# Second norm of the projection's input: scale from the first norm's variance, rows scaled by ScalarE

## The diff under test

The second norm's statistics are no longer taken. GpSimd works out the variance of the normalized rows from the first norm's variance and inverse root, as `mv * rstd * rstd`, adds eps and takes the inverse root of that (`rstd2`). The mean of the normalized rows is taken as zero. ScalarE multiplies the rows by `rstd2` (four Identity activations of 128x256, with a zero column as the bias) right after the root of the lengths and ahead of the copies of the chunk before. VectorE keeps the first norm alone.

```diff
-    DVE_STEPS = 2 * LN_STEPS + 8 + KT
+    DVE_STEPS = LN_STEPS + 8 + KT
...
# VectorE
-            def second_norm(st, c):
-                dve.wait_ge(s_x0, c + 1)
-
-                dve.wait_ge(s_xt, c)
-                layernorm(st, c, x0, xn, 2, s_xn)
...
+            def first_norm(st, c):
+                dve.wait_ge(s_x, 16 * (c + 1))
+
+                dve.wait_ge(s_x0out, 16 * c)
+                dve.wait_ge(s_rstd2, c)
+                dve.wait_ge(s_xn, c)
+                for t in range(TPC):
+                    ins = v.bn_stats(stats[:, t, :], xin[:, t, :])
...
+                for t in range(TPC):
+                    ins = v.tensor_scalar(x0[:, t, :], xin[:, t, :], mv[:, t, 0:1], rstd[:, t:t + 1],
                                           ALU.subtract, ALU.mult)
+                ins.then_inc(s_x0, 1)
...
                 v.tensor_reduce(ssq[:, :, :].rearrange("p t h -> p (t h)"), by_head(sq), AX.X, ALU.add).then_inc(s_ssq, 1)
-                if after:
-                    second_norm(st, c + 1)
                 dve.wait_ge(s_nrm, c + 1)
...
# GpSimd
+            def roots(c):
+                pool.wait_ge(s_var, c + 1)
                 g.tensor_tensor(veps[:, :], mv[:, :, 1], epst[:, :], ALU.add).then_inc(s_veps, 1)
+                pool.wait_ge(s_veps, c + 1)
+                pool.wait_ge(s_x0, c)
                 g.tensor_tensor(rstd[:, :], veps[:, :], neghalf[:, :], ALU.pow).then_inc(s_rstd, 1)
+                pool.wait_ge(s_rstd, c + 1)
+                g.tensor_tensor(var2[:, :], mv[:, :, 1], rstd[:, :], ALU.mult).then_inc(s_var2, 1)
+                pool.wait_ge(s_var2, 2 * c + 1)
+                g.tensor_tensor(var2[:, :], var2[:, :], rstd[:, :], ALU.mult).then_inc(s_var2, 1)
+                pool.wait_ge(s_var2, 2 * c + 2)
+                g.tensor_tensor(veps[:, :], var2[:, :], epst[:, :], ALU.add).then_inc(s_veps2, 1)
+                pool.wait_ge(s_veps2, c + 1)
+                pool.wait_ge(s_xn, c)
+                g.tensor_tensor(rstd2[:, :], veps[:, :], neghalf[:, :], ALU.pow).then_inc(s_rstd2, 1)
...
# ScalarE
+            def second_norm(c):
+                act.wait_ge(s_x0, c + 1)
+                act.wait_ge(s_rstd2, c + 1)
+                act.wait_ge(s_xt, c)
+                for t in range(TPC):
+                    ins = s.activation(xn[:, t, :], x0[:, t, :], ACT.Identity, bias=zero[:, :], scale=rstd2[:, t:t + 1])
+                ins.then_inc(s_xn, 1)
...
                 s.activation(nrm[:, :, :], ssq[:, :, :], ACT.Sqrt).then_inc(s_nrm, 1)
+                if after:
+                    second_norm(c + 1)
                 if before:
                     turned_back(c - 1)
...
+            second_norm(0)
+            act.wait_ge(s_const, 16 * NLOADS)
             turned_in(0)
```

More of the change, by code:

```diff
@@ L99, in project_phase @@
         rstd = sb("rstd", [P, TPC])
+        var2 = sb("var2", [P, TPC])
+        rstd2 = sb("rstd2", [P, TPC])
+        zero = sb("zero_col", [P, 1])
         xnt = sb("xnt", [P, KT, CH])
@@ L126, in project_phase @@
         s_rstd = sem("p1_rstd")
+        s_var2 = sem("p1_var2")
+        s_veps2 = sem("p1_veps2")
+        s_rstd2 = sem("p1_rstd2")
         s_x0 = sem("p1_x0")
@@ L197, in _ @@
             v.memset(carry[:, :], 0.0).then_inc(s_dve, 1)
-            def layernorm(st, c, src, out, nth, out_sem):
+            v.memset(zero[:, :], 0.0).then_inc(s_dve, 1)
+            def first_norm(st, c):
[3 more added lines that the diff above has]
+                dve.wait_ge(s_xn, c)
                 for t in range(TPC):
-                    ins = v.bn_stats(stats[:, t, :], src[:, t, :])
+                    ins = v.bn_stats(stats[:, t, :], xin[:, t, :])
                 st.step(ins)
@@ L209, in layernorm @@
                 ins.then_inc(s_var, 1)
-                dve.wait_ge(s_rstd, 2 * c + nth)
+                dve.wait_ge(s_rstd, c + 1)
                 for t in range(TPC):
-                    ins = v.tensor_scalar(out[:, t, :], src[:, t, :], mv[:, t, 0:1], rstd[:, t:t + 1],
+                    ins = v.tensor_scalar(x0[:, t, :], xin[:, t, :], mv[:, t, 0:1], rstd[:, t:t + 1],
                                           ALU.subtract, ALU.mult)
[L214 to L221, removed]
-            def second_norm(st, c):
-                dve.wait_ge(s_x0, c + 1)
-                dve.wait_ge(s_xt, c)
-                layernorm(st, c, x0, xn, 2, s_xn)
+                ins.then_inc(s_x0, 1)
             def by_head(x):
@@ L235, in body @@
             def body(c, before, after):
-                st = Steps(dve, s_dve, c * DVE_STEPS + 4 + 2 * LN_STEPS)
+                st = Steps(dve, s_dve, c * DVE_STEPS + 5 + LN_STEPS)
                 def step(ins):
@@ L284, in body @@
                     assert st.count == DVE_STEPS, st.count
-            st = Steps(dve, s_dve, 4)
+            st = Steps(dve, s_dve, 5)
             first_norm(st, 0)
-            second_norm(st, 0)
             dve.wait_ge(s_const, 16 * NLOADS)
@@ L294, in _ @@
             g = nc.gpsimd
-            pool.wait_ge(s_dve, 4)
-            def root(nth):
-                pool.wait_ge(s_var, nth + 1)
+            pool.wait_ge(s_dve, 5)
+            def roots(c):
+                pool.wait_ge(s_var, c + 1)
                 g.tensor_tensor(veps[:, :], mv[:, :, 1], epst[:, :], ALU.add).then_inc(s_veps, 1)
-                pool.wait_ge(s_veps, nth + 1)
+                pool.wait_ge(s_veps, c + 1)
+                pool.wait_ge(s_x0, c)
                 g.tensor_tensor(rstd[:, :], veps[:, :], neghalf[:, :], ALU.pow).then_inc(s_rstd, 1)
+                pool.wait_ge(s_rstd, c + 1)
[7 more added lines that the diff above has]
+                g.tensor_tensor(rstd2[:, :], veps[:, :], neghalf[:, :], ALU.pow).then_inc(s_rstd2, 1)
             def body(c, before, after):
                 if after:
-                    root(2 * (c + 1))
-                    root(2 * (c + 1) + 1)
+                    roots(c + 1)
                 pool.wait_ge(s_qkn, c + 1)
@@ L318, in body @@
                 ins.then_inc(s_rs, 1)
-            root(0)
-            root(1)
+            roots(0)
             pool.wait_ge(s_const, 16 * NLOADS)
@@ L327, in _ @@
             s = nc.scalar
-            act.wait_ge(s_const, 16 * NLOADS)
+            act.wait_ge(s_dve, 5)
+            def second_norm(c):
[5 more added lines that the diff above has]
+                ins.then_inc(s_xn, 1)
             def turned_in(c):
```

## The program it belongs to

```python
def _layernorm(x, axis=-1, eps=1e-05):            # outer norm, no gain
    m = jnp.mean(x, axis=axis, keepdims=True)
    v = jnp.var(x, axis=axis, keepdims=True)
    return (x - m) / jnp.sqrt(v + eps)

def _L0_attn_ref(x, ...):                          # called with _layernorm(x)
    residual = x
    mu = jnp.mean(x, axis=-1, keepdims=True)       # second norm
    var = jnp.mean(jnp.square(x - mu), axis=-1, keepdims=True)
    xn = (x - mu) * jax.lax.rsqrt(var + eps) * ln1_g + ln1_b
    q = _l2norm((xn @ Wq).reshape(Bx, Tx, H, Dh))
    k = _l2norm((xn @ Wk).reshape(Bx, Tx, H, Dh))
    v = (xn @ Wv).reshape(Bx, Tx, H, Dh)
    clock = softplus(xn @ clock_w + clock_b)
    gj = -softplus(xn @ gate_w + gate_b)
    gcp = exp(clip(cumsum(gj, axis=1), -60.0, 50.0))
    p = xn @ p_w + p_b
    ...
```

## The kernel as it stood

| what | value |
|---|---|
| median of 3 runs | 2541.86 us (2540.58 to 2544.78) |
| the profiled execution's own time | 2541.74 us |
| its span in the trace | 2539.9 us |
| TensorE busy | 2033.5 us (80%) |
| VectorE busy | 1149.5 us (45%) |
| ScalarE busy | 1494.1 us (59%) |
| GpSimd busy | 765.8 us (30%) |

### Profiler output for the unedited kernel

How to read it: one execution, slowest core, us unless ns; L and a number is a source line. 1 busy time by engine, 2 the same in 40 slices (tenths; PEclk the granted TensorE clock), 3 DMA queues, 4 the chain that set the end, 5 groups by cost and what they waited for, 6 DMA issues and landing times. The chain is left out here.

```text
span 2539.9 us, 37120 instructions
## 1 busy us (share of the span) xinstructions
PE 2033.5 (80%) x11670; PEld 1085.6 (43%) x11671; DVE 1149.5 (45%) x2180; ACT 1494.1 (59%) x1911; POOL 765.8 (30%) x574
## 2 busy tenths in 40 slices
PE   5666310049999999999999997899976999999970
PEld 3334200013323233222223222566654888888860
DVE  5888777756422222121111110366654555555553
ACT  2555411138999999999999995233322444444430
POOL 2444266620000000000000000234323777777764
PEclk9888755559999999999999998999996999999985
DMA  3111145544333222222222222011102222222223
GB/s 72 66 66 58 42 132 169 181 107 105 88 88 80 67 73 71 67 65 73 65 65 65 65 63 66 25 42 42 42 25 74 90 90 93 93 93 87 93 64 124
DMA packets 120413, 199.05 MB, mean 78 GB/s; under 512 B 22257, under 2 KB 46065, under 8 KB 120306
## 3 DMA queue, kind: packets, MB, share of 16 engines
q1 hardware_dynamic: 109554, 176.64, 24.7%
q10 hardware_dynamic: 8448, 12.58, 1.3%
q0 software_dynamic: 2304, 8.39, 1.0%
HBM read 147.23 MB, written 46.14 MB: 76 GB/s over the span
## 5 line engine op out<-in xcount | busy, mean ns | idle before, releaser
L893 ACT ACTIVATE ex<-ps_s 128x1024 f32<-128x1024 f32 (+3 forms) x1152 | 984.5, 1130 | 64.0 <-DVE ps_s L956 55.4
L926 PE MATMUL ps_o<-ex,vx 128*32 128x512 f32 (+3 forms) x4608 | 580.8, 577 | 0.4 <-ACT ex L893 0.4
L909 PE MATMUL ps_s<-qs,ks 48*128 48x512 f32 (+3 forms) x2304 | 500.8, 478 | 64.8 <-DMA ks<-rows_scratch 40.0
L909 PEld LDWEIGHTS ps_s<-qs,ks 48*128 48x128 f32 x2304 | 214.5, 186 | 627.4 <-ACT ex L893 455.4
L956 DVE TENSOR_TENSOR ps_s<-ps_s,causal 128x256 f32<-128x256 f32 x256 | 102.4, 430 | 730.9 <-PE ps_s L909 730.9
L1154 POOL DMA_DIRECT2D xc<-in_x x1 | 0.9, 948 | 1031.6 <-POOLq L794 1031.6
L1711 DVE SCALAR_TENSOR_TENSOR y<-ps_yy,comb,y 128x256 f32 x480 | 199.2, 477 | 149.1 <-issue 145.8
L1643 POOL TENSOR_TENSOR wl<-raw,wh 128x768 fp32r<-128x768 f32 x122 | 226.3, 1855 | 24.5 <-ACT wh L1618 24.5
L1649 POOL TENSOR_TENSOR hlo<-hh,hhi 128x512 fp32r<-128x512 f32 x120 | 156.0, 1300 | 148.2 <-ACT hhi L1629 148.2
L1625 ACT ACTIVATE sg<-ps_g 128x512 f32<-128x512 f32 x120 | 71.9, 599 | 186.7 <-PE ps_u L1663 186.7
L663 PE MATMUL ps_ct<-ident,stage 128*128 128x128 f32 x64 | 17.8, 434 | 177.0 <-POOL stage L626 177.0
(11 more groups left out here) (195 smaller groups left out, 3059.5 us busy)
## 6 DMA issues: line engine op xcount, KB each, us to landing
ks<-rows_scratch SPq DMA_DIRECT2D x288, 192.0 KB, 3.3
raw<-in_experts_w SPq DMA_DIRECT2D x122, 384.0 KB, 2.9
rows_scratch<-high SPq DMA_DIRECT2D x64, 256.0 KB
qs<-rows_scratch SPq DMA_DIRECT2D x64, 192.0 KB, 4.0
qkt_scratch<-qkt ACTq DMA_DIRECT2D x8, 1024.0 KB, 4.2
qk_in<-qkt_scratch SPq DMA_DIRECT2D x16, 512.0 KB, 4.1
rows_scratch<-low SPq DMA_DIRECT2D x32, 256.0 KB
xin<-in_x SPq DMA_DIRECT2D x8, 512.0 KB, 4.4
```

The costliest lines, as they stand in the source:

```text
L893: s.activation(ex[step % ERING][:, 2 * p:2 * p + 2, off:], ps_s[u % SRING][:, :, off:], ACT.Exp, scale=DH ** -0.5 / QSCALE).then_inc(s_ex, 1)
L909: ins = t_.matmul(ps_s[u % SRING][:, i, off:], ks[s % KRING][lo:lo + SROWS, p, j * P:(j + 1) * P], qs[n % 2][lo:lo + SROWS, p, off:], star ...
L926: ins = t_.matmul(ps_o[n % 2][h * VW:(h + 1) * VW, off:], vx[:, kb, head, :], ex[step % ERING][:, h, off:], start=opens(step), stop=closes ...
```

## Measured

The edit saved 0.73% of the run time.

| what | before | after |
|---|---|---|
| median | 2541.74 us (4 runs, 2540.58 to 2544.78) | 2523.64 us (4 runs, 2521.95 to 2525.08) |
| ratio after to before | | 0.9927, 95% interval 0.991 to 0.9944 |
| span in the profiled execution | 2539.9 us | 2523.3 us |

The kernel became faster by 18.1 us, 0.7%. Repeated on another chip the changed kernel took 2522.17 us beside 2542.73 us for the kernel before (ratio 0.9921, 0.9904 to 0.9937). The prediction was 2528 us, 2520 to 2536.

The account below looks back on a forecast made before the run. In the projection, TensorE's loop (31.05 us with the scaling) was to limit instead of VectorE with ScalarE (30.4), against 33.09 before; seven chunk bodies x 2.0 = 14 us, giving 2528 us, 2520 to 2536 in 8 of 10 cases.

Parts of the forecast that it names:

- the part of VectorE's work that outlasted the root: Projection chunk: second norm holds VectorE's clamp from 141.27 to 144.02 us; without it the loop shortens about 2.7 us, to 30.4.
- The second loop: Projection, path over TensorE: ScalarE's scaling, estimated 2.0 us before the copies, lengthens it from 29.05 to 31.05 us, above 30.4.
- the strongest way to slower: Projection: scaling forces a 1.3 us table load and 1.8 us more at lower clock; loop 34.2 us, kernel about 2550; slower 0.04.
- The term that was mis-sized: Projection phase: seven chunk bodies gain 2.0 us each, 14 us in all, 19 at best.
- loading hides the first chunk's norm: Start of the projection: loading hides the first chunk's norm; seven chunk bodies gain.
- GpSimd was rightly charged nothing: Projection chunk: GpSimd's four extra small operations on four columns finish before ScalarE gets to the scaling; charged nothing.

## Looking back

### Why the prediction was right, and in which terms it was off

**Main cause.** Before the change the second norm occupied VectorE until 2.75 us after ScalarE had finished the square root of the q and k lengths (root ready at 141.27 us, VectorE's clamp of the lengths at 144.02). Reciprocal, q/k product, rotation, and running sum of the gate with its clip all follow that clamp, and the clip releases ScalarE for the next chunk. Taking the norm off VectorE let the clamp follow the root within 0.03 us. Chunks of 33.09 us (from one clip to the next) became chunks of 30.4 to 31.5 us, and the last chunk's clip came 15.8 us earlier, of the 18.1 us by which the medians differ (20.6 us in the repetition on another chip).

**It is the wait, not the amount of work.** The prediction counted only the part of VectorE's work that outlasted the root. With the second statistics put back on VectorE (1.8 us of work) the kernel took 2522.8 us, as fast as the changed kernel (0.9922 of the kernel before, against 0.9921 and 0.9927), and the clamp still followed the root by 0.04 us. With the scaled rows put back as well, so that the clamp started 1.24 us after the root, chunks went to 31.56 us and the kernel to 2528.4 us, 6.3 us slower than the changed kernel beside it (2522.2 us). Against the 30.38 us of chunks in which nothing delays the clamp, a clamp that is 1.24 us late costs 1.18 us, and one that is 2.75 us late, as before the change, 2.71 us. If all 3.3 us of work counted, it would have been some 23 us. The Trainium skill, "Perfetto Trace Analysis", section "Identifying the Most-Contended Engine", says to optimize the engine of the highest occupancy first. By busy time VectorE was that engine in this stage (28.6 of 33 us, TensorE 22 to 23, ScalarE 18), and relieving it paid, but 1.8 us of the relief per chunk bought nothing: what the work stood in front of decided.

**The second loop, forecast and found.** The prediction said that ScalarE's scaling, placed ahead of its copies of the transposed q and k of the chunk before, for which TensorE waits, would lengthen the path over TensorE from 29.05 to 31.05 us and make it the limit instead of 30.4. In the trace the scaling takes 2.06 us, and from the root's end at 103.46 us to the last qk product at 129.93 it is 26.47 us, where the prediction had 24.5 + 2.0. The last of ScalarE's four squares of q and k waits 0.2 to 0.3 us for its product in every chunk from the third to the last, and these take 30.5 to 31.5 us. With the scaling left out the chunks take 30.38 us and the wait is gone; with the scaling moved behind the copies they take the same 30.38 us with all the work done; with it done twice they take 32.6 us on average and the kernel 2534.5 us. What the prediction named as the strongest way to slower did not come: no table load stands between the root and the scaling, and the v and clock products that follow averaged 5.44 us in chunks that had 5.20 us before, not 1.8 us more. The Trainium skill, "ScalarE: Activation LUTs", section "What ACT_TABLE_LOAD costs", gives an activation 186 ns plus 0.833 ns per element plus some 93 ns for each operand that is a column, with some 93 ns of overlap from one to the next. For 256 elements and two columns that is an estimate of 585 ns, and of 2.06 us for four in a row; the trace agrees, with a mean of 585 ns and 2.06 us for the four.

**The term that was mis-sized.** The prediction gave each of seven chunk bodies 2.0 us, 14 us in all; the trace has 15.8 us up to the last clip. Three parts of that sum were off. The chunk that follows the first (30.37 us) was not limited by TensorE: in the first chunk's body there are no copies of an earlier chunk, which leaves its path shorter (23.7 us from the root's end to the last qk product, against 26.47). It gained 2.74 us, and the first chunk had gained as much already. TensorE's loop was taken as one number, 31.05 us, from a single chunk whose 16 v and clock products took 5.55 us. They vary with the clock, and the loop with them: 31.53 us in the chunk with 5.96 us of these products, 30.78 us with 5.23. The five chunks average 31.03 us, so this term came out right in the mean, but by luck: the chunk that was read happened to have products of nearly average length. And the last chunk, which gains nothing from the change, came out 0.36 us longer (30.51 against 30.15 us), as its last square too now waits for TensorE's product (0.24 us). The first two chunks bring 5.86 us where the sum had 4.0, the next five 10.3 where it had 10.0, and the last takes 0.36 back: 15.8 us.

**The start was not neutral.** The prediction held that loading hides the first chunk's norm. The norm is hidden, but its scaling on ScalarE brings the engine's first table load ahead of the first transposes: TensorE's first products behind these transposes start at 20.30 us instead of 21.82. The 16 of them ran 9.89 us instead of 8.80, and 0.43 us of the head start was left at the first sum of squares. The first five took 4.63 us where all 16 take 7.13 us in later chunks; the granted clock is recorded as 1.00 in both kernels there, so the records don't explain the difference. With the scaling left out the load is back behind the transposes and the first clip comes at 61.17 us instead of 59.53.

**GpSimd was rightly charged nothing.** Its second inverse root is ready at 97.95 us, 5.4 us before ScalarE begins to scale. VectorE's wait for the first inverse root is 0.09 us longer (1.49 against 1.40 us), ahead of 2.09 us in which VectorE stands idle anyway.

**What stays open.** Between 15.8 us in the profiles and 18.1 us in the medians lie 2.3 us, and the gain measured on the other chip was 20.6 us. The phases behind the projection are the same code and took between 2243.1 and 2251.5 us over eight profiles, which is more than that difference, so it can't be assigned. For the same reason the two variants with chunks of 30.38 us, 3.6 us better between the clips, show no clearly shorter whole time (2522.6 and 2522.7 us against 2522.2 and 2523.6 us of the changed kernel, which ran on other chips; 0.9917 and 0.9912 of the kernel before against 0.9921 and 0.9927, with intervals of some 0.0017 to either side); that the 3.6 us would reach the end was not shown.

### What to carry to other kernels

Ask of each operation on a busy engine which result of another engine it makes wait: only the part that outlasts that result is worth removing. Before moving work to an engine with idle time, write down the second loop through that engine and its slack (here 4 us), and put the work behind what others wait for: the same 2.06 us cost 0.4 to 1.2 us in each chunk from the third on ahead of the copies and nothing behind them. For a change inside one stage measure the stage too; the rest of this kernel scatters by more than several of the effects studied.

### What the runs showed of the hardware

The time of the same 16 v and clock products on TensorE varied with the granted clock, from 4.38 us in one chunk of the kernel before to 5.96 us in one of the changed kernel. This is the table by stretches of the changed kernel, each stretch being one such group (stretch, us, busy time and count of PE, PEld, DVE, ACT and POOL, PEclk, DMA share, GB/s):

```profile
76.22:82.18 5.96, 5.96 (x19) 4.60 (x19) 5.93 (x6) 1.97 (x7) 5.96 (x6) 0.64 0.48 177
...
107.72:113.29 5.57, 5.57 (x19) 4.26 (x19) 5.54 (x6) 1.98 (x7) 5.57 (x5) 0.69 0.50 188
...
231.34:236.55 5.21, 5.21 (x19) 4.00 (x19) 5.17 (x6) 1.97 (x7) 5.21 (x5) 0.73 0.54 201
```

Length times granted clock is 3.8 us in each. TensorE stood idle 6.26 us before the transposes ahead of these products in the last two of these three chunks, and 8.20 us in the first, and the mean clocks lie between its two levels, 1.2 and 2.4 GHz. In the first of the three the granted clock is 0.50 in each microsecond up to 80.2 us and 1.00 from 81.2 us; ahead of the second it is 1.00 while TensorE transposes (98.66 to 99.70 us), and after the idle time it is 0.50 again (105 to 111 us). So the clock rises within the group of products, and the full-speed part is longer in some chunks. With the scaling done twice these products alternated between about 5.6 and 4.5 us, and so did the chunks (33.24, 32.03, 33.05, 31.89 us); a chunk less its products stayed at 27.5 us. The chunk of a loop that TensorE closes is therefore no constant here, while the loop of VectorE and ScalarE repeats to 0.02 us. The Trainium skill, "TensorE: Matmul & The Clock Gate", section "Part 1: The HAM clock gate (the "warmup" mystery)", describes these two levels and says that the full one is granted only after activity; these rows agree.

ScalarE's Identity followed the square root with no table load between (root at 103.15 us, scaling at 103.36), and each table load that did occur took 1.28 us with the next operation starting 0.01 to 0.02 us behind it.
